# Input projections of a fused block: the bias on GpSimd, products one step later, row halves in turn

**Profile.** One profiled execution on the slowest core, in us unless ns is written; L12 is line 12 of the kernel. 1 busy time (PEld: TensorE's weight loads), 2 busy tenths in 40 slices (PEclk: granted clock), 3 DMA queues, 4 the chain that ended last, 5 costly groups with the idle time before them and its releaser, 6 DMA issues. The chain is left out here.

```text
span 11139.2 us, 226466 instructions
## 1 busy us (share of the span) xinstructions
PE 9225.2 (83%) x74360; PEld 5744.1 (52%) x74361; DVE 7022.1 (63%) x9766; ACT 5822.8 (52%) x7867; POOL 2899.5 (26%) x1766
## 2 busy tenths in 40 slices
PE   9888879888894899999999957999999999427527
PEld 6777765544541455555555523555555555226426
DVE  0776648777783677777676735777777777241242
ACT  2222222222221787777787736888888888221221
POOL 0000013333331333333333312333333433000000
PEclk9556679999996999999999968999999999668769
DMA  4222225555557223222222234233223223313415
GB/s 121 74 78 87 83 84 151 148 147 149 147 153 168 74 78 79 73 76 77 74 78 74 78 75 113 78 80 82 78 79 82 78 78 78 74 39 124 135 45 165
DMA packets 1467390, 1068.06 MB, mean 96 GB/s; under 512 B 963318, under 2 KB 1159238, under 8 KB 1466202
## 3 DMA queue, kind: packets, MB, share of 16 engines
q1 hardware_dynamic: 1446364, 1026.72, 34.5%
q10 hardware_dynamic: 20480, 33.57, 0.9%
HBM read 765.02 MB, written 227.71 MB: 89 GB/s over the span
## 5 line engine op out<-in xcount | busy, mean ns | idle before, releaser
L1597 DVE SCALAR_TENSOR_TENSOR sa_prod<-sa_group,sa_hat_y 120x1536 f32<-120x1536 f32 x1024 | 1795.3, 1753 | 1290.4 <-PE sa_group L1318 1286.1
L1521 POOL TENSOR_TENSOR sa_moved<-sa_moved,sa_hat_y 120x1536 f32<-120x1536 f32 x512 | 1767.5, 3452 | 2513.8 <-ACT sa_moved L1409 2513.8
L1318 PE MATMUL sa_group<-sa_hat_x,sm_sel 32*120 32x512 f32 x9216 | 1760.8, 646 | 102.1 <-issue 88.7
L1356 PEld LDWEIGHTS sa_result<-sa_prod,sa_table 120*64 120x64 f32 x24576 | 1334.4, 137 | 587.5 <-issue 391.7
L1356 PE MATMUL sa_result<-sa_prod,sa_table 120*64 120x128 f32 x24576 | 1554.9, 276 | 0.0
L1462 ACT ACTIVATE sa_far<-sa_xy,sa_node_x 96x512 f32<-96x512 f32 x1548 | 1022.5, 708 | 0.0
L1409 ACT ACTIVATE sa_moved<-sa_group 120x1536 f32<-120x1536 f32 x512 | 742.9, 1451 | 502.9 <-PE sa_group L1318 502.9
L1586 DVE SCALAR_TENSOR_TENSOR sa_hat_x<-sa_far,sa_slope 96x1024 f32<-96x1024 f32 x772 | 933.9, 1210 | 0.1
L282 PE MATMUL pr_ppr<-pr_wc,pr_xs 64*128 64x128 f32 x4096 | 780.9, 434 | 149.0 <-DVE pr_pre L337 144.7
L1467 ACT ACTIVATE sa_slope<-sa_far,sa_slow_end 96x1024 f32<-96x1024 f32 x774 | 890.0, 1150 | 25.3
L1311 PE MATMUL sa_group<-sm_z,sm_om_w 97*96 97x512 f32 x1548 | 782.4, 645 | 77.5 <-DMA sm_om_w<-low_om_scratch 77.5
(11 more groups left out here) (330 smaller groups left out, 13286.3 us busy)
## 6 DMA issues: line engine op xcount, KB each, us to landing
sa_table<-table_scratch SPq DMA_DIRECT2D x774, 360.0 KB
pr_xs<-in_x SPq DMA_DIRECT2D x512, 128.0 KB, 2.6
ge_xd<-ge_x1T SPq DMA_DIRECT2D x512, 128.0 KB, 2.4
table_scratch<-su_wide SPq DMA_DIRECT2D x72, 648.0 KB
sm_z<-xr_scratch SPq DMA_DIRECT2D x262, 128.0 KB
sa_xa<-xr_scratch SPq DMA_DIRECT2D x258, 128.0 KB, 3.1
sa_xa<-x_scratch SPq DMA_DIRECT2D x258, 128.0 KB, 3.1
st_xs<-in_x SPq DMA_DIRECT2D x256, 128.0 KB, 2.6
```

Of the source, the lines that this page charges most:

```text
L1318: last = nc.tensor.matmul(group[0:KROWS, g, third, :], sel[strip, :], src(strip), start=True, stop=True)
L1356: last = nc.tensor.matmul(result[C * half:C * half + C, u, 0, P * (k % 2):P * (k % 2) + P], table[:, u, third, 2 * k + j, :], tokens[:, k] ...
L1521: pool.tensor_tensor(moved[:, k], moved[:, k], hat_y[:, u], ALU.mult).then_inc(prod_pool, 1)
L1597: nc.vector.scalar_tensor_tensor(out=prod[:, k].rearrange("p t n -> p (t n)"), in0=group[0:KROWS, g].rearrange("p t n -> p (t n)"), scalar ...
```

**Timings so far.**

- time, median of 3 executions: 11292.89 us (11132.73 to 11309.18)
- the profiled execution's own time: 11141.08 us
- its span: 11139.2 us
- TensorE busy: 9225.2 us, 83% of the span
- VectorE busy: 7022.1 us, 63%
- ScalarE busy: 5822.8 us, 52%
- GpSimd busy: 2899.5 us, 26%
- the matmuls of the projections, line 282: 780.9 us busy, 4096 records of 434 ns, from 289 to 1447 us of the span
- line 337, scale and bias on VectorE: 552.8 us busy, 2048 of 343 ns
- line 310, sigmoid on ScalarE: 213.5 us busy, 512 of 417 ns
- GpSimd from 288 to 1500 us: 0.00 us busy
- granted TensorE clock, 650 to 770 us: 0.50

**Computes.**

```python
x = x + _L0_conv_ref(_ln_c(x), ...)        # x: (2, 64, 256, 256) f32

def _L0_conv_ref(i, ...):
    x = jnp.transpose(i, (0, 2, 3, 1))
    x = _ln(x, ln_in_w, ln_in_b)
    a = jax.nn.sigmoid(x @ W_ag + b_ag) * (x @ W_ap + b_ap)
    b = jax.nn.sigmoid(x @ W_bg + b_bg) * (x @ W_bp + b_bp)
    g = jax.nn.sigmoid(x @ W_g + b_g)
    t = jnp.einsum('bikc,bjkc->bijc', a, b)
    out = g * (_ln(t, ln_out_w, ln_out_b) @ W_i + b_i)
    return jnp.transpose(out, (0, 3, 1, 2))
...
```

**Change tried.** VectorE scales a half step with one multiplication of 128x512, the reciprocal deviations being broadcast over the columns, and GpSimd adds the bias in place. `pre` and `gate` get a second buffer, and VectorE multiplies gate and value of a step after it has scaled the next step. TensorE waits once for a whole step's scaling, and takes the two row halves of the input in turn.

```diff
--- before.py
+++ after.py
@@ -195,8 +195,8 @@
         lnb_rep = s.sb("lnb_rep", [C, P])
         bias = s.sb("bias", [P, 4 * HC])
         xs = s.sb("xs", [P, 4, N])
-        pre = s.sb("pre", [P, 2, 4, 4, HC])
-        gate = s.sb("gate", [P, 2, 4, 2, HC])
+        pre = s.sb("pre", [P, 2, 2, 4, 4, HC])
+        gate = s.sb("gate", [P, 2, 2, 4, 2, HC])
         ab = s.sb("ab", [P, 2, HC, 2, H])
         tout = s.sb("tout", [P, 2, 2, W])
         ppr = s.ps("ppr", [P, 4, 4, 4, HC])
@@ -208,7 +208,7 @@
         x_in = [s.sem(f"x_in{u}") for u in range(4)]
         setup_done = s.sem("setup_done")
         wln_ready, w_centred, bias_sum, w_ready = s.sem("wln_ready"), s.sem("w_centred"), s.sem("bias_sum"), s.sem("w_ready")
-        projected, biased, gated, ab_ready = s.sem("projected"), s.sem("biased"), s.sem("gated"), s.sem("ab_ready")
+        projected, scaled, biased, gated, ab_ready = (s.sem(n) for n in ("projected", "scaled", "biased", "gated", "ab_ready"))
         t_summed, t_copied = s.sem("t_summed"), s.sem("t_copied")
         t_stored = [s.sem(f"t_stored{u}") for u in range(2)]
         block = s.block()
@@ -255,6 +255,13 @@
             pool.wait_ge(const_in, 16 * 5)
             pool.wait_ge(setup_done, 2)
             pool.tensor_scalar(lnb_rep[:, :], lnb_rep[:, :], lnb[0:C, :], None, ALU.mult).then_inc(setup_done, 1)
+            with pool.Fori(0, PASSES) as p:
+                with pool.Fori(0, STEPS // 2) as i2:
+                    for u in range(2):
+                        for half in range(2):
+                            pool.wait_ge(scaled, 4 + 2 * (p * STEPS + 2 * i2 + u) + half + 1)
+                            both = pre[:, u, half].rearrange("t g q n -> t g (q n)")
+                            pool.tensor_tensor(both, both, bias[:, None, :].to_broadcast([P, 4, 4 * HC]), ALU.add).then_inc(biased, 1)
 
         @block.tensor
         def _(pe):
@@ -275,17 +282,17 @@
                         i = p * STEPS + 4 * i4 + u
                         pe.wait_ge(w_ready, 2 * (p + 1))
                         pe.wait_ge(x_in[u], 32 * (p * (STEPS // 4) + i4 + 1))
-                        for half in range(2):
-
-                            pe.wait_ge(biased, 2 * i + half + 1)
-                            for g in range(4):
+                        pe.wait_ge(scaled, 2 * i + 2)
+                        for g in range(4):
+                            for half in range(2):
                                 last = nc.tensor.matmul(
                                     ppr[:, 2 * (u % 2) + half, g].rearrange("t q n -> t (q n)"),
                                     xs[half * C:half * C + C, u, g * P:g * P + P],
                                     wc[half * C:half * C + C].rearrange("k q n -> k (q n)"), start=True, stop=True)
-                            last.then_inc(projected, 1)
-
-                pe.wait_ge(ab_ready, 2 + 2 * STEPS * (p + 1))
+                                if g == 3:
+                                    last.then_inc(projected, 1)
+
+                pe.wait_ge(ab_ready, 4 + 2 * STEPS * (p + 1))
                 for c in range(HC):
 
                     if c >= 2:
@@ -298,16 +305,16 @@
 
         @block.scalar
         def _(act):
-            act.sem_inc(ab_ready, 2)
+            act.sem_inc(ab_ready, 4)
             act.preload_act_table(ACT.Sigmoid)
             with act.Fori(0, PASSES) as p:
-                with act.Fori(0, STEPS) as i1:
-                    i = p * STEPS + i1
-                    for half in range(2):
-                        act.wait_ge(biased, 4 + 2 * i + half + 1)
-
-                        act.wait_ge(ab_ready, 2 * i + half + 1)
-                        nc.scalar.activation(gate[:, half], pre[:, half, :, 0:2], ACT.Sigmoid).then_inc(gated, 1)
+                with act.Fori(0, STEPS // 2) as i2:
+                    for u in range(2):
+                        i = p * STEPS + 2 * i2 + u
+                        for half in range(2):
+                            act.wait_ge(biased, 2 * i + half + 1)
+                            act.wait_ge(ab_ready, 2 * i + half + 1)
+                            nc.scalar.activation(gate[:, u, half], pre[:, u, half, :, 0:2], ACT.Sigmoid).then_inc(gated, 1)
                 for c in range(HC):
                     act.wait_ge(t_summed, p * HC + c + 1)
 
@@ -317,7 +324,7 @@
         @block.vector
         def _(dve):
             dve.wait_ge(const_in, 16 * 5)
-            dve.sem_inc(biased, 4)
+            dve.sem_inc(scaled, 4)
             with dve.Fori(0, PASSES) as p:
                 dve.wait_ge(w_in, 16 * 12 * (p + 1))
                 nc.vector.tensor_scalar(wln[:, :, :], wraw[:, :, :], lnw[:, :], None, ALU.mult).then_inc(wln_ready, 1)
@@ -325,36 +332,38 @@
                 nc.vector.tensor_copy(bias[:, :], pb[:, :]).then_inc(w_ready, 1)
                 dve.wait_ge(w_centred, p + 1)
                 nc.vector.tensor_copy(wc[:, :, :].rearrange("k q n -> k (q n)"), pw[:, :]).then_inc(w_ready, 1)
-                with dve.Fori(0, STEPS // 2) as i2:
-                    dve.wait_ge(w_ready, 2 * (p + 1))
-                    for u in range(2):
-                        def add_bias(half):
-                            dve.wait_ge(projected, 8 + 2 * (p * STEPS + 2 * i2 + u) + half + 1)
-
-                            dve.wait_ge(ab_ready, 2 * (p * STEPS + 2 * i2 + u) + half + 1)
-                            for g in range(4):
-                                col = 8 * (2 * i2 + u) + 2 * g + half
-                                last = nc.vector.scalar_tensor_tensor(
-                                    out=pre[:, half, g].rearrange("t q n -> t (q n)"),
-                                    in0=ppr[:, 2 * u + half, g].rearrange("t q n -> t (q n)"),
-                                    scalar=rstd[:, bass.ds(p // 2, 1), bass.ds(col, 1)].rearrange("t a b -> t (a b)"),
-                                    in1=bias[:, :], op0=ALU.mult, op1=ALU.add)
-                            last.then_inc(biased, 1)
-
-                        def products(half):
-                            dve.wait_ge(gated, 2 * (p * STEPS + 2 * i2 + u) + half + 1)
-                            dst = ab[:, :, :, :, bass.ds(4 * (2 * i2 + u) + 2 * half, 2)]
-                            for q in range(2):
-                                last = nc.vector.tensor_tensor(
-                                    dst[:, q].rearrange("k c h r -> k r h c"),
-                                    gate[:, half, :, q].rearrange("k (r h) c -> k r h c", r=2),
-                                    pre[:, half, :, 2 + q].rearrange("k (r h) c -> k r h c", r=2), ALU.mult)
-                            last.then_inc(ab_ready, 1)
-
-                        add_bias(0)
-                        add_bias(1)
-                        products(0)
-                        products(1)
+                dve.wait_ge(w_ready, 2 * (p + 1))
+
+                def scale(step, u):
+                    for half in range(2):
+                        dve.wait_ge(projected, 8 + 2 * (p * STEPS + step) + half + 1)
+                        dve.wait_ge(ab_ready, 2 * (p * STEPS + step) + half + 1)
+                        by_row = rstd[:, :, :].rearrange("t b (i g h) -> t b i g h", g=4, h=2)
+                        nc.vector.tensor_tensor(
+                            pre[:, u, half].rearrange("t g q n -> t g (q n)"), ppr[:, 2 * u + half].rearrange("t g q n -> t g (q n)"),
+                            by_row[:, bass.ds(p // 2, 1), bass.ds(step, 1), :, half:half + 1].rearrange("t a b g h -> t (a b g) h").to_broadcast(
+                                [P, 4, 4 * HC]), ALU.mult).then_inc(scaled, 1)
+
+                def products(step, u):
+                    for half in range(2):
+                        dve.wait_ge(gated, 2 * (p * STEPS + step) + half + 1)
+                        dst = ab[:, :, :, :, bass.ds(4 * step + 2 * half, 2)]
+                        for q in range(2):
+                            last = nc.vector.tensor_tensor(
+                                dst[:, q].rearrange("k c h r -> k r h c"),
+                                gate[:, u, half, :, q].rearrange("k (r h) c -> k r h c", r=2),
+                                pre[:, u, half, :, 2 + q].rearrange("k (r h) c -> k r h c", r=2), ALU.mult)
+                        last.then_inc(ab_ready, 1)
+
+                scale(0, 0)
+                with dve.Fori(0, STEPS // 2 - 1) as i2:
+                    scale(2 * i2 + 1, 1)
+                    products(2 * i2, 0)
+                    scale(2 * i2 + 2, 0)
+                    products(2 * i2 + 1, 1)
+                scale(STEPS - 1, 1)
+                products(STEPS - 2, 0)
+                products(STEPS - 1, 1)
 
                 dve.wait_ge(t_summed, HC * (p + 1))
 
```

**Forecast.** VectorE was taken to set the projections' pace at 3.68 us a step; VectorE and GpSimd coupled would need about 2.95 us. Saving 0.73 us x 256 steps = 187 us gave 11110 us, between 10980 and 11270.

**Outcome.** About level: a run takes 0.32% more time than it did.

The changed kernel is slower by a third of a per cent: the ratio to the kernel before is 1.0032, with a 95% interval of 1.0022 to 1.0042, out of 20 executions of each. The execution times of either kernel fall into two groups some 175 us apart (the kernel before near 11130 and near 11300 us), so the medians, 11336.15 and 11220.02 us, depend on the mix of the groups, and the ratio, taken within a group, is the number to read.

What follows compares the result with a forecast made beforehand.

Steps and rivals of the forecast that it cites:

- with the same products: VectorE's four products of gate and value in a projection step, taken as unchanged at 1.20 us a step.
- The other side, as forecast: GpSimd's addition slowed to 1.9 us, a projection step 4.1 us, kernel 11400 us; slower by over 2% had chance 0.07.
- under 2 us: TensorE's time for a projection step if matmuls on alternating row halves overlap, in place of 3.10 us.
- a record of 0.59 us for one 32-row product alone: Evidence for overlapping row halves on TensorE: one product 0.59 us alone, five on different strips 1.44 us.
- the row of five: Five 32-row TensorE products on different strips, said to take 1.44 us together, as evidence for overlap.
- the 0.15 us of waiting for ScalarE: VectorE's wait in each projection step, about 0.15 us, said to go since products follow a step later.
- the pause at the edge of VectorE's loop: VectorE's loss of 0.56 us at every second projection step, kept in the forecast as 0.28 us a step.
- The 2.85 us for each engine: Projection step: VectorE 2.57 us of work plus 0.28 us loop edge; GpSimd 2.56 us, with a like edge 2.84 us.
- 2.95 for the pair: Projection step of about 2.95 us, for VectorE and GpSimd near 2.85 us each, coupled by semaphores.

**Why the prediction was wrong.**

The forecast was 11110 us, 187 us faster, from a step of 2.95 us in place of 3.68. The step became 3.81 us and the kernel slower, by a ratio of 1.0032 (1.0022 to 1.0042) where the forecast meant about 0.983. The projections, from their first matmul to the last copy of `t`, took 1256.4 us and not 1222.3.

**Main cause.** GpSimd's addition of the bias, a 128x512 instruction that reads SBUF, and VectorE's product of gate and value, which has both inputs in SBUF, do not run at the same time. In 251 of the 256 steps two of the four products are over 0.7 us long and end 0.23 to 0.25 us after an addition, and VectorE is stuck with them. Left without the addition, the changed kernel took 442 us less for the projections (814.0 for 1256.4 us), and a product 404 ns instead of 805. With the addition made on tiles that nobody waits for, the products stayed blocked (842 ns in the mean) and a step took 3.98 us, so it is no wait for data. With one input of the products in PSUM and the addition in place, they took 377 ns and the projections 916.1 us.

The Trainium skill has this on the page "SBUF — State Buffer", section "Who interferes with whom": a VectorE instruction with two SBUF inputs contends with a GpSimd instruction that reads SBUF, because its second input comes through a read interface that the two engines share, and the contention is an exclusive lock, in which the order of issue decides who blocks. The trace agrees: all 505 long products started while an addition ran, and ended 0.23 to 0.25 us after one. The same section of the Trainium skill says that a VectorE instruction with at most one SBUF input, outside the modes that use two ports, does not contend with GpSimd; the product with its second input in PSUM agrees with that, at 377 ns. That it is GpSimd's reading and not its writing that matters, no run here shows.

**The step that failed.** The prediction carried the products over "with the same products", 1.20 us a step, and so came to 2.57 us of work for VectorE. The products' mean rose from 378 to 805 ns; four times 427 ns are 1.71 us a step, and taking the addition out gave back 1.73. The whole change adds up from three differences a step: 3.68 to 2.97 us by all parts but the bias's move (the kernel with the bias back on VectorE), 2.97 to 2.08 us by what the move takes off VectorE (the kernel without an addition), and 2.08 to 3.81 us by the addition's meeting with the products. The move thus costs 1.73 and saves 0.89 us, a net of 0.84 us a step or 215 us, and the projections with the bias back on VectorE were 217 us shorter than the changed kernel's.

**The other side, as forecast, had the wrong victim.** The forecast's way to a slower kernel saw a slower GpSimd, 1.9 us for an addition because of VectorE's traffic, and 11400 us. The addition took 1292 ns; VectorE was held up. When two engines are run together either can be held up, and here it was the one on the critical path. The trace of the kernel before had a sample of it. In this timeline of a later phase a VectorE instruction with both inputs in SBUF starts during a GpSimd one that reads SBUF, and takes 1.35 us, where the median of its line is 425 ns:

```profile
1802.55 1.26 POOL L625 TENSOR_TENSOR ge_xr<-ge_x2T,ge_r2s 128x512 f32<-128x512 f32 x1
1802.74 1.35 DVE L856 TENSOR_TENSOR ge_eq<-ge_eq,ge_rank 128x256 f32<-128x256 f32 x1
```

**What was right.** An instruction of 128x512 from PSUM was put at 0.68 us and took 669 ns, and the addition at 1.28 us took 1292 ns. Taking the row halves in turn made TensorE faster, as forecast: eight matmuls that needed 3.10 us took 2.08 us, both at a granted clock of 0.50. The page "TensorEngine Tiling (Array Packing)" of the Trainium skill, section "Theoretical Speedup", gives up to 2× for a small dimension of up to 64; here it was 3.10/2.08, 1.5. The forecast had said under 2 us, and nothing hung on the rest, since TensorE then idled 1.74 us a step. Its evidence was weak, though. It took a record of 0.59 us for one 32-row product alone, but that record starts at 1803.34, together with the row of five at 1803.35; and records of one engine overlap without any change of halves, as the projections' 434 ns records did before the change, sixteen in 3.10 us.

**What was sized too low.** The gain of the other parts was. Products a step later were credited with the 0.15 us of waiting for ScalarE alone, and the pause at the edge of VectorE's loop was kept, 0.28 us a step. With the bias on VectorE and all the rest of the change in place a step took 2.97 us, 0.71 less than before, and the projections were 183 us shorter. TensorE had held VectorE up by only 12.9 us in all before the change, so little of that can be the row halves by themselves; but at 3.10 us a step TensorE would have been the next limit, so at most 0.58 of the 0.71 us could have come without them (an estimate, 3.68 less 3.10). The two were not run apart. The 2.85 us for each engine, and 2.95 for the pair, were too long as well: VectorE's step without the addition was 2.08 us, and with one product input in PSUM GpSimd, which had no idle time within the steps, set 2.47 us. That kernel's projections were 306 us shorter than before the change, so without the meeting the forecast of 187 us would have been too small.

**What to carry to other kernels.**

Before work is moved from VectorE to GpSimd to run beside it, list the VectorE instructions that will run at the same time and count their inputs in SBUF: in this kernel those with two ran after GpSimd's addition and not beside it, which cost 1.73 us a step to save 0.89. A record that is far longer than others of its line and ends shortly after a record of the other engine can be a wait, though the profile books it as busy with no idle time before it. And when a change has several parts, one that sits on the critical path can hide that the others are good: here 183 us were won and 217 lost.

**What the runs showed of the hardware that was not expected.**

- The waiting product got its turn between two additions. The two additions of a step followed each other (803.92 to 805.18, and from 805.16), yet the first product ended at 805.43, inside the second addition's record of 1.31 us. Whether the second addition is held up in turn is open: it has 1319 ns in the mean, the first 1266, but the additions that ran beside products with one input in PSUM had 1300 ns.
- The pause of 0.56 us at VectorE's loop edge did not show when products ran a step later: the starts of the steps were 3.81 and 3.82 us apart in the changed kernel, and 2.08, 2.08 and 2.06 us in the one without the addition. No run isolates why.
- The eight matmuls in alternating row halves took 2.08 us in the changed kernel at a granted clock of 0.50 (1.2 GHz), and 1.16 us in the kernel without the addition, where a stretch around one such group was granted 1.00 (2.4 GHz). The row of the windows view gives length, TensorE and its weight loads, VectorE, ScalarE and GpSimd busy, then the clock, the DMA share and GB/s:

```profile
803.10:804.40 1.30, 1.16 (x16) 0.97 (x16) 1.30 (x6) 0.42 (x1) 0.00 (x0) 1.00 0.00 0
```
